# A transformer chain on one Trainium2 core: the prologue cut into steps of 512 tokens, its sine products on ScalarE, and section 1's loads placed inside section 0

## The chip, the core and the metric

The kernel runs on one NeuronCore of a Trainium2 chip. The metric is the device time of one execution in microseconds (us); the profiled execution's span is the time from its first instruction to its last. TensorE (PE) does the matmuls, VectorE (DVE), ScalarE (ACT) and GpSimd (POOL) the rest, and SyncE (SP) issues most DMAs.

## The reference, cut to what matters

Four layers follow each other on x of shape (2, 1024, 256). What the change touches is the first layer and the beginning of the second, and the small hyper network of the fourth.

```python
# layer 0: a rotation inside each group of four features, angles per batch element
out = stack([x0*ct + x1*st, -x0*st + x1*ct, x2*cp + x3*sp, -x2*sp + x3*cp])
# layer 1
emb = silu(sin_emb(timestep)) @ W_ada + b_ada
scale, shift = split(emb)
x = layernorm(src) * (1 + scale) + shift
q, k, v = x @ Wq + bq, x @ Wk + bk, x @ Wv + bv        # 16 heads of 16
scores = q k^T / 4 + attention_bias                     # bias: (2, 16, 1024, 1024) float32
probs = softmax(where(src_mask, -inf, scores))
x = x + (probs v) @ Wo + bo;  then a feed-forward block
# layer 2: an adapter with an expert matrix chosen per batch element
# layer 3: a style from a hyper network, then a routed mixture of 8 experts, top 2
hyp = relu(se @ hyp_w1 + hyp_b1) @ hyp_w2 + hyp_b2
sty = relu(hyp @ sty_w1 + sty_b1) @ sty_w2 + sty_b2
gamma = softplus(first half of sty)
```

## The kernel before

All five engines run programs written out by hand, with semaphores between them. There are three stages: the prologue (to about 84 us), attention (to about 635 us), and the feed-forward, adapter, routing and expert stage.

**Prologue.** x is loaded with tokens on the partitions into `xraw`, 1 MB per batch element. DVE rotates 8 tiles of 128 tokens at a time: for each of four features, a product with a sine into `rot` (L1355, L1357) and a fused product with the cosine and sum (L1356, L1358). It then takes statistics (L1360, L1363), adds epsilon, waits for ScalarE's square root (`deviation`, L1086), and normalises (L1379). The rotated and normalised tokens are `xm`. TensorE transposes them in units "t" of 512 tokens by 128 features (L676); ScalarE applies the conditional scale and shift (`ada`) on the way to `XT` (L1105). Then come units "qk" (L687: 128 features of queries or keys by 512 tokens) and "v" (L692: two tiles of values). The list `ring` sets the order of the units; unit r uses PSUM bank r mod 6, and waits until unit r-6 has been taken out of it. Before, `ring` is four t units of batch 0, its 8 qk and 4 v units, and the same for batch 1 (the v units behind the first four qk units of each batch).

Each qk unit is split in a high and a low part: ScalarE writes the rounded value (`parts[x % SB][:, 0]`, L1115, semaphore `hi_done`), DVE the rest (L1394, `lo_done`). SP stores both parts, 512 KB, to DRAM (`q_parts`, `k_parts`; semaphores `st_parts`). There are SB = 5 such buffers, and unit x waits in ScalarE for the store of unit x-5. They lie in the places of bias tiles j = 3 to 7 of the attention stage.

The hyper network (5 steps of tiny matmuls in L655 to L664, each followed by a tiny ScalarE step in L1067 to L1076) stands in front of all of this on TensorE and ScalarE. POOL then computes the softplus together with ScalarE's Exp and Ln (L1080, L1082), and after it the choice of the adapter's expert matrix (L507 to L526, for both batch elements).

**Attention.** Four sections s (2 batch elements by 2 groups of 8 heads), in each 8 query tiles qt, in each 8 heads j. Section s reads queries and keys back from DRAM into `QF` (half s % 2), as `section_pieces`. Each (qt, j) needs a bias tile of 512 KB in `SC[:, j]`, loaded by `bias_tile` on SP once the transposes of the previous one are done (`tslot_done`). For odd j POOL adds the mask first (L537), for even j TensorE adds it (L706). TensorE multiplies queries by keys (L713), DVE adds the bias and takes the row maximum (L1423), POOL or ScalarE subtract it, TensorE transposes (L781), ScalarE takes the exponential (L1158), and TensorE multiplies by values (L724). Before, SP loads the pieces of sections 0 and 1 during the stores of the prologue, and those of sections 2 and 3 inside sections 1 and 2, one piece of 256 KB behind every second bias tile of qt 1 to 4 (`body` on SP).

On SP the prologue ends with

```python
for j in range(HPC - SB, HPC):
    k = (j - (HPC - SB) + 1) % SB
    sp.wait_ge(st_parts[k], 16 * len(range(k, 4 * SEC, SB)))
    bias_tile(0, 0, j)
```

that is, bias tiles 3 to 7 of the first query tile load when the last stores out of their places have landed. TensorE passes from prologue to attention at L696 to L700: it waits for all `lo_done`, all `v_done`, the fifth `hyp_ev` and the pieces of section 0.

Of the kernel before, what the change touches and what calls it, by code (L numbers as in the profile page):

```python
# [26 lines left out]
P = 128  # L27
B, S, D, H, HD = 2, 1024, 256, 16, 16
DC = D // P
N = B * S  # L30
# [5 lines left out]
BLK = 512  # L36
FF = 1024
# [69 lines left out]
def build(nc, a, out):  # L107
    ctx = ExitStack()
    with ctx:
# [81 lines left out]
        ada = carve(arena_pt, 2 * DC * B).rearrange("p (c b) -> p c b", b=B)  # L191
        parts = [SC[:, HPC - SB + (k + SB - 1) % SB, :].bitcast(F32R).rearrange("p (g t) -> p g t", t=BLK) for k in range(SB)]
# [80 lines left out]
        ld_x = [sem(f"ld_x{b}") for b in range(B)]  # L273
# [37 lines left out]
        units = []  # L311
        for s in range(SEC):
            units += [("qk", 4 * s + k) for k in range(4)]
            if s % DC == 0:
                units += [("v", 4 * (s // DC) + k) for k in range(4)]

        def qk_unit(x):
            s, key, n = x // 4, (x % 4) // 2, x % 2
            return s // DC, s % DC, key, (s // DC) * S + n * BLK


        half_units = len(units) // 2
        ring = [("t", g) for g in range(4)] + units[:half_units] + [("t", g) for g in range(4, 8)] + units[half_units:]
# [18 lines left out]
        def _(sp):  # L342
# [6 lines left out]
            xv = a["x"].rearrange("b (t p) d -> b p t d", p=P)  # L349
# [10 lines left out]
            load(xraw[:, QT:2 * QT, :], xv[1], ld_x[1])  # L360
            for k, n in enumerate(("wq", "wk", "wv")):
                load(w_qkv[k], a[n].rearrange("(c p) n -> p c n", p=P), ld_w)
# [24 lines left out]

            sp.wait_ge(ld_m0, 16)
            for j in range(HPC - SB):
                bias_tile(0, 0, j)  # L390
            for x in range(4 * SEC):
                _, c, key, t0 = qk_unit(x)
# [4 lines left out]
                if 0 <= s < DC and third >= 0:  # L397

                    for k in range(SB):
                        sp.wait_ge(st_parts[k], 16 * len(range(k, 4 * s + 4, SB)))  # L400
                    if s == 1:
                        sp.wait_ge(xt_done, 2 * NT // 4)
                    load_pieces(s, 4, 3 * third, 3)
            for j in range(HPC - SB, HPC):
                k = (j - (HPC - SB) + 1) % SB
                sp.wait_ge(st_parts[k], 16 * len(range(k, 4 * SEC, SB)))
                bias_tile(0, 0, j)

            def body(s, qt):
                i = s * QT + qt  # L410
                for j in range(HPC):
# [4 lines left out]
                    if isinstance(qt, int) and 1 <= s < SEC - 1 and 1 <= qt <= 4 and j % 2 == 0:  # L416

                        if qt == 1 and j == 0:
                            sp.wait_ge(qk_done, s * TPS)
                        load_pieces(s + 1, 2, 4 * (qt - 1) + j // 2, 1)  # L420
# [10 lines left out]
            for s in range(SEC):  # L431
                peel = 5 if 1 <= s < SEC - 1 else 1
# [44 lines left out]
        def _(pool):  # L477
# [5 lines left out]
            pool.wait_ge(ld_x[1], 16)  # L483
# [7 lines left out]
            pool.wait_ge(hyp_ev, 5)  # L491
            g = sty[:, 0:2, :].rearrange("p c b -> p (c b)")
            link(ts(hyper[:, 16:20], g, 0.0, -2.0, ALU.max, ALU.mult))
            tt(hyper[:, 20:24], g, hyper[:, 16:20], ALU.add).then_inc(sp_in, 1)
            link(ts(hyper[:, 36:40], g, 0.0, None, ALU.max))
            pool.wait_ge(sp_exp, 1)
            ts(hyper[:, 28:32], hyper[:, 24:28], 1.0, None, ALU.add).then_inc(sp_in, 1)
            pool.wait_ge(sp_exp, 2)
            link(tt(g, hyper[:, 36:40], hyper[:, 32:36], ALU.add))
# [1287 lines left out]
```

## Time and profile before

| | |
|---|---|
| time, median of 3 runs | 1177.95 us (1176.52 to 1182.12) |
| time of the profiled execution | 1178.27 us |
| its span | 1176.4 us |
| mean granted TensorE clock | 0.956 of full speed |
| busy: PE, ACT, DVE, POOL | 1064.2, 766.8, 702.1, 625.3 us |
| moved by DMA | 240.72 MB, mean 205 GB/s |

The time is taken outside the chip's profile and is 1.87 us longer than the span of the same execution. Starts in the rows below are counted from the start of the span.

### The profile page before, as it was taken

How to read it: one execution, taken by the hardware profiler on the slowest of the kernel's cores; microseconds unless marked ns; L12 is line 12 of the kernel's file. 1: busy time of each engine (PE TensorE's matmuls, PEld its weight loads, DVE VectorE, ACT ScalarE, POOL GpSimd, SP SyncE). 2: the span in 40 equal slices, each digit the busy share in tenths (PEclk: the TensorE clock that was granted, in tenths of full speed). 3: DMA queues.
4: the chain of work that ended last, by engine and by line, in shares of the span. 5: the costliest groups of instructions: out<-in, count | busy, mean ns of one | idle time of the engine just before them, and what ended most of it. 6: DMA issues, size and time to landing. Idle time of an engine off the chain costs nothing.

```text
span 1176.4 us, 27194 instructions
## 1 busy us (share of the span) xinstructions
PE 1064.2 (90%) x10235; PEld 855.2 (73%) x10360; DVE 702.1 (60%) x1371; ACT 766.8 (65%) x1433; POOL 625.3 (53%) x470
## 2 busy tenths in 40 slices
PE   2988999999999999989999899998529999999995
PEld 2546777777776777767777557656529999999995
DVE  6735656665665666646663206437567787878872
ACT  3446888888887888868884233252217778787872
POOL 3836777789999777857781000000024545454533
PEclk9998999999999999989999999998658999999998
DMA  8498777799789887887770000010365777878752
GB/s 261 138 401 314 254 258 262 262 331 333 277 264 297 306 312 256 276 289 258 256 252 2 1 0 1 1 36 1 119 206 183 233 236 223 248 214 252 206 141 27
DMA packets 107238, 240.72 MB, mean 205 GB/s; under 512 B 14848, under 2 KB 55808, under 8 KB 107136
## 3 DMA queue, kind: packets, MB, share of 16 engines
q1 hardware_dynamic: 96032, 222.57, 55.3%
q0 software_dynamic: 11104, 16.71, 6.9%
q8 instruction: 74, 1.21, 0.4%
q14 instruction: 28, 0.23, 0.1%
HBM read 218.20 MB, written 18.94 MB: 202 GB/s over the span
## 4 chain that ended last, share of the span: by engine, by line
PE 73%; POOL 10%; DVE 6%; issue 4%; DMA 4%; ACT 2%; SPq 0%; DVEq 0%; POOLq 0%; ACTq 0%
PE ps L1007 22%; PE ps L781 16%; PE ps L724 8%; PE ps L713 6%; POOL arena_b L537 6%; PE ps L879 5%; PE ps L886 3%; PE ps L706 3%; POOL arena_b L544 3%; PE ps L687 2%; PE ps L855 1%; POOL MN L488 1%; DMA k_parts<-arena_b 1%; PE ps L838 1%; DVE tail L1465 1%
## 5 line engine op out<-in xcount | busy, mean ns | idle before, releaser
L1423 DVE CUSTOM_DVE_ANT_0 arena_b<-ps,arena_b 128x1024 f32<-128x1024 f32 x256 | 304.1, 1223 | 212.4 <-PE ps L713 192.0
L1158 ACT ACTIVATE arena_pt<-ps 128x512 f32<-128x512 f32 x512 | 282.9, 599 | 71.4 <-PE ps L781 71.2
L537 POOL TENSOR_TENSOR arena_b<-arena_b,MN 128x1024 f32<-128x1024 f32 x128 | 274.1, 2141 | 13.5 <-DMA arena_b<-in_fside 11.9
L781 PE MATMUL ps<-consts,arena_b 128*128 128x128 f32 x2048 | 269.1, 279 | 0.6 <-POOL arena_b L544 0.6
L781 PEld LDWEIGHTS ps<-consts,arena_b 128*128 128x128 f32 x2048 | 226.2, 142 | 32.3 <-issue 26.8
L544 POOL TENSOR_SCALAR arena_b<-arena_b,rowmax 128x1024 f32<-128x1024 f32 x128 | 143.5, 1121 | 109.8 <-DVE rowmax L1423 109.3
L1144 ACT ACTIVATE arena_b<-arena_b,rowmax 128x512 f32<-128x512 f32 x256 | 186.3, 728 | 16.2 <-DVE rowmax L1423 16.2
L609 POOL DMA_INDIRECT out_rows<-ysb,ctxT x46 | 90.0, 1957 | 124.2 <-DVE ysb L1712 114.2
L724 PE MATMUL ps<-arena_pt,V 128*32 128x128 f32 x4096 | 139.0, 277 | 0.7 <-DVE ctxq L1410 0.7
L724 PEld LDWEIGHTS ps<-arena_pt,V 128*32 128x32 f32 x4096 | 104.7, 110 | 46.8 <-issue 46.4
L594 POOL DMA_DIRECT2D out_rows<-arena_qk x1 | 0.8, 794 | 222.0 <-ACT arena_pt L1227 222.0
L1007 PE MATMUL ps<-hsTh,EW1h 128*128 128x256 f32 x368 | 107.5, 292 | 3.8 <-ACT eh L1298 2.2
L1007 PE MATMUL ps<-hsTh,EW1l 128*128 128x256 f32 x368 | 105.5, 287 | 0.0
L1007 PE MATMUL ps<-hsTl,EW1h 128*128 128x256 f32 x368 | 105.4, 287 | 0.0
L1007 PE MATMUL ps<-EW2l,ehh 128*128 128x256 f32 x368 | 104.2, 283 | 0.0
L1007 PE MATMUL ps<-EW2h,ehh 128*128 128x256 f32 x368 | 104.2, 283 | 0.0
L1007 PE MATMUL ps<-EW2h,ehl 128*128 128x256 f32 x368 | 104.2, 283 | 0.0
L1297 ACT ACTIVATE ehh<-ps,ctxT 128x256 fp32r<-128x256 f32 x184 | 94.6, 514 | 14.2 <-PE ps L1007 14.2
L713 PE MATMUL ps<-QF 64*128 64x512 f32 x512 | 95.3, 451 | 9.2 <-DVE rowmax L1423 9.2
L1298 ACT ACTIVATE eh<-ps,ctxT 128x256 f32<-128x256 f32 x184 | 96.0, 522 | 0.0
L1699 DVE TENSOR_TENSOR ehl<-eh,ehh 128x2048 fp32r<-128x2048 f32 x23 | 52.7, 2293 | 55.8 <-ACT eh L1298 55.8
L713 PEld LDWEIGHTS ps<-QF 64*128 64x128 f32 x512 | 38.8, 188 | 64.9 <-issue 50.4
(235 smaller groups left out, 1755.2 us busy)
## 6 DMA issues: line engine op xcount, KB each, us to landing
arena_b<-in_fside SPq DMA_DIRECT2D x256, 512.0 KB, 4.6
arena_b<-in_e_w SPq DMA_DIRECT2D x46, 1024.0 KB, 5.7
q_parts<-arena_b SPq DMA_DIRECT2D x8, 512.0 KB, 6.9
k_parts<-arena_b SPq DMA_DIRECT2D x8, 512.0 KB, 9.0
QF<-q_parts SPq DMA_DIRECT2D x8, 512.0 KB, 6.8
QF<-k_parts SPq DMA_DIRECT2D x8, 512.0 KB, 10.6
QF<-q_parts SPq DMA_DIRECT2D x16, 256.0 KB, 5.3
QF<-k_parts SPq DMA_DIRECT2D x16, 256.0 KB, 5.1
```

The costliest lines, as they stand in the source:

```text
L537: tt(SC[:, j, :], SC[:, j, :], m.rearrange("p a k -> p (a k)"), ALU.add).then_inc(masked, 1)
L544: ts(SC[:, j, :], SC[:, j, :], -1.0, rowmax[:, j:j + 1], ALU.mult, ALU.add).then_inc(sub_even, 1)
L609: pool.indirect_dma_start(out=out[:, :], out_offset=bass.IndirectOffsetOnAxis(ap=now_s[k][:, h:h + 1], axis=0), in_=ysb[k][:, h, :], in_of ...
L713: last = mm(ps[:, 2 * hb + half, :], QS[s % 2][part, m, qt * P:(qt + 1) * P], KS[s % 2][part, m, half * BLK:(half + 1) * BLK], start=hb == ...
L724: last = mm(ps[32 * r:32 * r + 32, 7, 2 * P:3 * P], V[:, b * QT + kb, v0:v0 + 32], PT[:, e, r, kb * P:(kb + 1) * P], start=kb == 0, stop=k ...
L781: last = pe.transpose(ps[:, 4 + g % TBANKS, t * P:(t + 1) * P], SC[:, j, half * BLK + t * P:half * BLK + (t + 1) * P], ident)
L1007: last = mm(dst, x, y, start=t == 0, stop=t == len(terms) - 1)
L1144: go(part, part, ACT.Identity, bias=rowmax[:, j:j + 1], scale=-1.0).then_inc(sub_odd, 1)
L1158: go(PT[:, e, r, half * BLK:(half + 1) * BLK], ps[:, 4 + (16 * i + 2 * j + half) % TBANKS, :], ACT.Exp, scale=-1.0).then_inc(exp_done, 1)
L1297: go(ehh[k % 2][:, f, :], bank, ACT.Relu, bias=eb1[k][:, f:f + 1])
L1298: go(eh[:, f, :], bank, ACT.Relu, bias=eb1[k][:, f:f + 1]).then_inc(up_evA, 1)
L1423: v.tensor_tensor_reduce(out=SC[:, j, :], in0=ps[:, 2 * (j % 2):2 * (j % 2) + 2, :].rearrange("p a k -> p (a k)"), in1=SC[:, j, :], scale= ...
```

## The change

x is loaded in four pieces of 512 tokens (`x_half`), and rotation, statistics and normalisation run per piece (`rotate(n)`, `normalise(n)`). The sine products move to ScalarE (`times_sin(n)`), into 16 separate tiles `xs`; DVE keeps the fused products with the cosine. The ring is ordered so that the units of a piece follow its transposes, with a section's units now alternating between queries and keys per piece, and pieces 2 and 3 are prepared on DVE between the units. The five steps of the hyper network are placed behind five of the units on TensorE and ScalarE; softplus is placed between the two halves of POOL's expert choice, and takes Exp and a biased Ln in one go in ScalarE's program behind unit v 6. ScalarE loads the square root's table right behind Silu, by a dummy operation. The mask's scaling is spread over eight units. The loads on SP are reordered, and ada's matmuls wait for their weights alone. On SP, section 1's pieces leave the prologue and are loaded inside section 0 like those of the later sections, and bias tiles 3 to 5 are issued between the last stores.

```diff
-            load(consts[:], a["consts"], ld_c)
+            def x_half(n):
+                b, h = divmod(n, 2)
+                load(xraw[:, HT4 * n:HT4 * n + HT4, :], xv[b][:, HT4 * h:HT4 * h + HT4, :], ld_x[n])
...
             load(small[:, 0:4], a["angles"], ld_c)
             load(ids[:], a["ids"], ld_c)
-            load(xraw[:, 0:QT, :], xv[0], ld_x[0])
+            load(consts[:], a["consts"], ld_c)
+            x_half(0)
+            load(w_ada, a["w_ada"].rearrange("(c p) n -> p c n", p=P), ld_ada)
             load(cols[:], a["cols"], ld_c2)
-            load(w_ada, a["w_ada"].rearrange("(c p) n -> p c n", p=P), ld_c2)
+            x_half(1)
+            for k, n in enumerate(("wq", "wk", "wv")):
+                load(w_qkv[k], a[n].rearrange("(c p) n -> p c n", p=P), ld_w)
+            x_half(2)
             load(rows, a["rows"], ld_c2)
+            x_half(3)
             load(pack64[:], a["pack64"], ld_c2)
...
+        ring = []
+        for b in range(B):
+            c0, c1, t, v0 = 8 * b, 8 * b + 4, 4 * b, 4 * b
+            ring += [("qk", c0), ("qk", c0 + 1), ("t", t + 2), ("t", t + 3), ("v", v0), ("v", v0 + 1),
+                     ("qk", c0 + 2), ("qk", c0 + 3), ("v", v0 + 2), ("v", v0 + 3), ("qk", c1), ("qk", c1 + 1)]
+            if b == 0:
+                ring += [("t", 4), ("t", 5)]
+            ring += [("qk", c1 + 2), ("qk", c1 + 3)]
+        ring = [("t", 0), ("t", 1)] + ring
+        HYPER_AT = [AT["qk", 1], AT["t", 3], AT["v", 0], AT["qk", 2], AT["qk", 3]]
...
+            def late_tile(j):
+                k = (j - (HPC - SB) + 1) % SB
+                sp.wait_ge(st_parts[k], 16 * len(range(k, 4 * SEC, SB)))
+                bias_tile(0, 0, j)
...
-                if 0 <= s < DC and third >= 0:
+                if s == 0 and third >= 0:
                     for k in range(SB):
                         sp.wait_ge(st_parts[k], 16 * len(range(k, 4 * s + 4, SB)))
                     load_pieces(s, 4, 3 * third, 3)
+                if x >= 4 * SEC - SB + 2:
+                    late_tile(x - (4 * SEC - SB + 2) + HPC - SB)
+            for j in range(HPC - 2, HPC):
+                late_tile(j)
...
-                    if isinstance(qt, int) and 1 <= s < SEC - 1 and 1 <= qt <= 4 and j % 2 == 0:
+                    if isinstance(qt, int) and s < SEC - 1 and 1 <= qt <= 4 and j % 2 == 0:
...
+            go(small[:, 158:159], cst(C_ONE, 1), ACT.Sqrt)
+            def times_sin(n):
+                act.wait_ge(ld_x[n], 16)
+                src = xraw[:, HT4 * n:HT4 * n + HT4, :].rearrange("p t (g f) -> p (t g) f", f=4)
+                for f in (0, 2):
+                    sin = small[:, 64 + f + n // 2:65 + f + n // 2]
+                    go(xs[n][f], src[:, :, f + 1], ACT.Identity, scale=sin)
+                    go(xs[n][f + 1], src[:, :, f], ACT.Identity, scale=sin).then_inc(xs_done, 1)
...
+            times_sin(0)
+            times_sin(1)
             deviation(0)
             act.wait_ge(ld_w, 48)
             go(w_qkv[0], w_qkv[0], ACT.Copy, scale=0.25).then_inc(wq_scaled, 1)
             act.wait_ge(ada_done, 1)
...
+                if r in HYPER_AT:
+                    hyper_out(HYPER_AT.index(r))
+                if (kind, x) == ("qk", 0):
+                    times_sin(2)
+                if (kind, x) == ("qk", 1):
+                    times_sin(3)
...
+            def rotate(n):
+                v.wait_ge(ld_x[n], 16)
                 for f in (0, 2):
-                    link(ts(rot, src[:, :, f + 1], sin, None, ALU.mult))
-                    link(stt(dst[:, :, f], src[:, :, f], cos, rot, ALU.mult, ALU.add))
...
+                    v.wait_ge(xs_done, 2 * n + f // 2 + 1)
+                    stt(dst[:, :, f], src[:, :, f], cos, xs[n][f], ALU.mult, ALU.add)
+                    last = stt(dst[:, :, f + 1], src[:, :, f + 1], cos, xs[n][f + 1], ALU.mult, ALU.subtract)
...
+            rotate(0)
+            normalise(0)
+            v.wait_ge(ld_c2, 16 * 3)
+            v.wait_ge(ada_mm, 1)
             for f in range(2 * DC):
                 last = ts(ada[:, f, :], ps[:, 6, B * f:B * f + B], ...
+            rotate(1)
+            normalise(1)
...
+                if (kind, x) == ("v", 0):
+                    rotate(2)
+                if (kind, x) == ("qk", 2):
+                    normalise(2)
+                if (kind, x) == ("v", 2):
+                    rotate(3)
+                if (kind, x) == ("qk", 4):
+                    normalise(3)
```

## Rows read from the trace of the kernel before

**Rows 1.** The chain that ended last, 0 to 140 us: start, us, what.

```profile
4.94 6.38 DMA pack<-in_pack
...
22.31 1.28 ACT L1082
...
25.60 2.69 DVE arena_qk L1379 x8
...
32.88 8.84 PE ps L687 x16
...
74.57 11.11 DMA k_parts<-arena_b
85.69 8.79 DMA arena_b<-in_fside
...
98.11 1.22 PE ps L713 x4
```

**Rows 2.** Timeline of DVE: start, us, line, operation, [idle before <-releaser].

```profile
9.06 0.68 DVE L1355 TENSOR_SCALAR tail<-arena_qk,small 128x512 f32<-128x512 f32 x1 [1.85 <-DMA arena_qk<-in_x]
9.77 1.12 DVE L1356 SCALAR_TENSOR_TENSOR arena_qk<-arena_qk,small,tail 128x512 f32<-128x512 f32 x1
...
16.58 2.71 DVE L1360 BATCH_NORM_STATS2 arena_pt<-arena_qk 128x6 f32<-128x256 f32 x8
...
20.09 0.60 DVE L1372 TENSOR_SCALAR arena_pt<-ps,cols 128x2 f32<-128x2 f32 x4
...
25.36 0.20 DVE L1377 RECIPROCAL small<-small 128x8 f32<-128x8 f32 x1 [4.60 <-ACT small L1086]
```

**Rows 3.** Timeline of ScalarE, prologue.

```profile
8.19 0.19 ACT L1063 ACTIVATE small<-small 128x2 f32<-128x2 f32 x1
...
25.24 0.61 ACT L1096 ACTIVATE arena_pt<-arena_pt 128x512 f32<-128x512 f32 x1
29.55 3.28 ACT L1105 ACTIVATE XT<-ps,arena_pt 128x512 f32<-128x512 f32 x4 [3.70 <-PE ps L676]
```

**Rows 4.** Timeline of POOL, prologue.

```profile
70.48 2.13 POOL L537 TENSOR_TENSOR arena_b<-arena_b,MN 128x1024 f32<-128x1024 f32 x1 [1.57 <-ACT MN L1092]
```

**Rows 5.** Timeline of TensorE: units of the prologue, and the start of attention.

```profile
41.55 7.07 PE L692 MATMUL ps<-arena_pt,XT 128*128 128x256 f32 x32
...
55.32 1.91 PE L676 MATMUL ps<-consts,arena_qk 128*128 128x128 f32 x16
59.93 8.80 PE L687 MATMUL ps<-XT,arena_pt 128*128 128x512 f32 x16 [2.70 <-issue]
...
75.47 7.03 PE L687 MATMUL ps<-XT,arena_pt 128*128 128x512 f32 x16
84.52 0.38 PE L706 MATMUL ps<-MN,id_bf 128*128 128x512 bf16 x1 [2.02 <-DVE arena_b L1394]
...
90.14 3.67 PE L781 MATMUL ps<-consts,arena_b 128*128 128x128 f32 x16
...
103.17 2.14 PE L781 MATMUL ps<-consts,arena_b 128*128 128x128 f32 x16
```

**Rows 6.** Windows: stretch, us, busy of five engines, PEclk, DMA share, GB/s.

```profile
10.00:20.00 10.00, 7.26 (x32) 6.83 (x32) 9.69 (x23) 0.95 (x4) 1.11 (x1) 1.00 0.93 274
...
70.00:80.00 10.00, 10.00 (x38) 6.90 (x37) 4.19 (x11) 1.78 (x3) 2.13 (x1) 1.00 1.03 399
...
92.00:93.00 1.00, 1.00 (x7) 1.00 (x6) 0.00 (x0) 0.60 (x1) 0.00 (x0) 0.50 1.03 420
```

**Rows 7.** Timeline of TensorE: one matmul of each query tile, sections 0 and 2.

```profile
206.94 0.27 PE L739 MATMUL ps<-consts,ctxq 128*128 128x128 f32 x1
223.38 0.27 PE L739 MATMUL ps<-consts,ctxq 128*128 128x128 f32 x1
...
391.76 0.27 PE L739 MATMUL ps<-consts,ctxq 128*128 128x128 f32 x1
408.20 0.27 PE L739 MATMUL ps<-consts,ctxq 128*128 128x128 f32 x1
```

More of the change, by code:

```diff
@@ L36 @@
 BLK = 512
+NX = N // BLK
+HT4 = BLK // P
 FF = 1024
@@ L490, in _ @@
             link = Chain(pool, pool_ch).link
[L491 to L499, printed above, removed]
-            ts(g, g, 1e-8, None, ALU.add).then_inc(hyp_ev, 1)
             pool.wait_ge(ld_ew, 16)
-            pool.wait_ge(ld_c2, 16 * 4)
+            pool.wait_ge(ld_c2, 16 * 3)
             pool.wait_ge(ids_done, 1)
@@ L688, in _ @@
                                   start=k == 0, stop=k == DC - 1)
+                    last.then_inc(proj_mm, 1)
                 else:
@@ L1092, in to_masked, with hyper_out @@
                 go(MN[:, t, :], MN[:, t, :], ACT.Copy, scale=MASKED).then_inc(mask_done, 1)
+            def hyper_out(step):
+                act.wait_ge(hyp_mm, step + 1)
+                if step == 0:
+                    act.wait_ge(ld_c2, 16 * 3)
+                    last = go(hyper[0:SUBD, 2:4], ps[0:SUBD, 7, 0:B], ACT.Copy)
+                elif step == 1:
+                    last = go(hyper[:, 4:6], ps[:, 7, 8:8 + B], ACT.Relu, bias=col("L3_cond_hyp_b1"))
+                elif step == 2:
+                    last = go(hyper[:, 6:8], ps[:, 7, 16:16 + B], ACT.Identity, bias=col("L3_cond_hyp_b2"))
+                elif step == 3:
+                    last = go(hyper[0:64, 8:10], ps[0:64, 7, 24:24 + B], ACT.Relu, bias=pack64[:, 1:2])
+                else:
+                    for c in range(4):
+                        last = go(sty[:, c, :], ps[:, 7, 32 + B * c:32 + B * c + B], ACT.Identity,
+                                  bias=col("L3_cond_sty_b2", c))
+                last.then_inc(hyp_ev, 1)
+            times_sin(0)
+            times_sin(1)
             deviation(0)
@@ L1097, in _ @@
             act.wait_ge(ada_done, 1)
-            p = 0
             for r, (kind, x) in enumerate(ring):
                 bank = ps[:, r % RING, :]
+                for n, unit in ((1, ("qk", 0)), (2, ("qk", 2)), (3, ("qk", 4))):
+                    if (kind, x) == unit:
+                        deviation(n)
                 if kind == "t":
@@ new lines, in _ @@
+            rotate(0)
+            normalise(0)
+            v.wait_ge(ld_c2, 16 * 3)
+            v.wait_ge(ada_mm, 1)
+            for f in range(2 * DC):
+                last = ts(ada[:, f, :], ps[:, 6, B * f:B * f + B], col("L1_cond_b_ada", f), 1.0 if f < DC else None,
+                          ALU.add, *([ALU.add] if f < DC else []))
+            link(ts(bq4[:], cols[:, COL_AT["L1_cond_bq"]:COL_AT["L1_cond_bq"] + DC], 0.25, None, ALU.mult))
+            v.engine_nop().then_inc(ada_done, 1)
```

210 lines of the change are left out of this document (92 added, 118 removed).

## The prediction, made before the change was run

> **What bounds the kernel now.** I read the chain that ended last first, from the start to 140 us, because the change touches only the prologue and the entry into attention; then the timelines of DVE, ScalarE and TensorE over the same stretch, then windows for the clock and the DMA share, and last one recurring matmul as a ruler for the attention period.
>
> The reader is to see four pieces. Up to 28.3 us nothing large runs on TensorE: it waits for the landing of the last of the `ld_c2` loads, runs the hyper network with ScalarE, ScalarE then loads three tables, and only then does the square root release the normalisation [rows 1]. DVE had the variance ready at 20 us and stood 4.60 us for that root [rows 2]. From 32.88 to 82.50 TensorE is the chain: units of 1.76 us, back to back but for a 2.70 us gap between the batches [rows 1, 5]. At the end of the prologue the chain changes to DMA: a store of keys takes 11.11 us and the bias tile behind it 8.79 us, at a DMA share of 1.03, which is full [rows 1, 6]. So the third pair of heads starts at 98.11, though the transposes ahead of it ended at 93.8 [rows 1, 5]. After that, attention runs at a steady 16.44 us a query tile [rows 7], which the change leaves alone.
>
> **The change, part by part.**
>
> *Up to the first qk unit.* The constants go third in SP's queue instead of first; I allow 0.3 us for the two small loads ahead of them (no row; 0 to 1). ScalarE was through with Silu at 8.38 [rows 3], so at 8.7. The square root's table load of 1.28 us and a tiny operation follow: 10.2. x's first 512 tokens are half of what had landed by 9.06 [rows 2], so they don't decide. A sine product is 128x256: between half of 0.61 us and 0.61 [rows 3]; I take 0.42, nearer to the half with a fixed part. Four end at 11.9, the first two at 11.0. DVE's fused product on half the width costs between 0.56 and 1.12 us [rows 2]; I take 0.60, since DVE ops of this size are mostly stream: the four end at 13.4. Statistics to variance took 3.51 us for 8 tiles [rows 2], 1.85 for four: 15.3. The root finds its table loaded and ScalarE idle: with the reciprocal 0.5 us, and four normalisations are half of 2.69 [rows 1]: the tokens are ready at 17.1, against 28.3.
>
> The next wait is new in its place. `ada` still waits for `pack`, which now stands behind all of x and the projection weights: 3.85 MB ahead of it instead of 2.0 MB, both from the shapes. It landed at 11.3 before [rows 1]; 1.85 MB more at 274 GB/s [rows 6] gives 18.0. Behind that wait on DVE stand `ada` (0.76 us with bq) and `rotate(1)`. Then ScalarE scales two t units, 0.82 us each [rows 3], and the first qk unit starts at 20.5 instead of 32.88: 12.4 us earlier. Bounds: 10 and 13.5.
>
> *From the first qk unit to the last.* Units at the full clock: 16 qk at 1.76 us, 8 v at 1.77, 6 remaining t at 0.48 [rows 5]; the hyper network's eight tiny matmuls, now between them, are 16 records of about 0.12 us like those of the transposes, 1.9. Sum 28.1 + 14.1 + 2.9 + 1.9 = 47.0 us. To that come waits: TensorE stops at the second and third hyper step and at t units 2 and 3, because ScalarE has the sine products of pieces 2 and 3 and the table-free hyper steps in its queue behind them; and the clock has to rise. Before, the same stretch had one gap of 2.70 and lost 1.8 us at each of two slow starts: 8.84 and 8.80 against 7.03 [rows 1, 5]. I take 3.0 for both together (bounds 1.8, one slow start, and 7). So 50.0 us, and the last qk unit ends at 70.5 instead of 82.50: 12.0 us earlier.
>
> The cover for what I cost at nothing: DVE has, in these 50 us, 16 splits, 8 value units and three pieces to prepare; at no more than 1.12 each [rows 2] and 6.0 a piece that is 45. ScalarE has 16 splits and 6 scalings at 0.82, 8 products at 0.42, 8 mask scalings at about 1.2 (twice 0.61), three table loads and small things: 38. Neither is the bound on the average; without that cover each us of excess is a us. DMA has 16 stores and 8 pieces of 512 KB, 12.6 MB in 50 us, 252 GB/s, against 399 shown with the queues full [rows 6]. POOL's expert choice ended at 68.9 [rows 4], behind the hyper network; its first half no longer waits for that, so I leave its end at 66 to 69, and the mask add of tile 1, 2.13 us, before the 73 us at which DVE wants it.
>
> *Into attention.* The 2.02 us from last matmul to first mask matmul [rows 5] stay: 72.5 instead of 84.52. Section 1's eight loads, 4.2 MB, 10.5 us at 399 GB/s, are gone from the queue in front of the last stores, so these land some 3 to 5 us after issue instead of 11.11. Tile 3 is released by the store of unit 11, and can be asked for at about 69; with a loading time like the 8.79 of [rows 1] at worst it is there at 78, and the mask is added by 80; it is wanted 7 us after the start. I expect it well ahead of the worst case. Then the third pair follows the transposes at once: 4.1 us less (98.11 against 94.0). The clock also stood at 0.50 (1.2 GHz) in that tile, first after the entry and again after the stall: 16 transposes took 3.67 instead of 2.14 [rows 5, 6]. The second of these goes: 1.2 us, a bit less than one such difference. Sum 5.3 (bounds: 0 if the tile is still late, 6).
>
> *Section 0 with section 1's pieces.* SP issues 16 pieces of 256 KB behind every second bias tile; what is queued behind each is the next bias tile, for which DVE or POOL wait. Section 2 does the same already: 16.44 us a query tile with pieces (408.20 less 391.76), 16.44 without (223.38 less 206.94) [rows 7]. Zero, covered by the bias tiles' lead; if the cover fails it is the rival below.
>
> **Sum.** 12.0 + 5.3 = 17.3 us off the profiled execution's 1178.27: 1161.0. That execution lies 0.3 above the median of the runs, so I say 1161.
>
> **A rule weighed against this.** The row says that after 2.70 us of idle TensorE, four qk units cost 8.80 instead of 7.03 [rows 5]. The Trainium skill, "TensorE: Matmul & The Clock Gate", Part 1: The HAM clock gate, says the default state is throttled and activity releases it, at two levels only. The row agrees. By it a prologue of short bursts would not get out of the lower level before the bursts join up: 1164 to 1167 instead of 1161, the first rival here.
>
> **The rivals.**
>
> *Slow clock and stops early on.* Between 17 and 34 us the units come in bursts (two t, two qk, two t, one v, one v), each behind ScalarE or DVE. If three or four of them are slow starts at 1.8 us each, or the hyper steps stop TensorE for longer, 6 to 8 us are lost instead of 3: 1164 to 1167. For it: both starts before were slow. Against: much of the loss lies beside ScalarE's work, which would make TensorE wait anyway.
>
> *The first tile still waits.* SP now issues tiles 3 to 5 between the last stores and each blocks SP for an older store; if stores still take about 11 us, the tiles come as late relative to the start as before, and 5.3 falls away: 1166. For it: the first three tiles and the stores share the queue. Against: a third of the bytes is gone.
>
> *The stores hold the ring.* Unit x waits for the store of x-5, and section 0's pieces, 4.2 MB, pass between the stores of units 5 to 8. If that stops ScalarE for 8 us more: 1169 to 1171. Against: 252 of 399 GB/s.
>
> *It goes better.* Waits cost 1.8 and the first tile, having no value matmuls for its first heads, catches up 2 us: 1154 to 1158.
>
> *Slower than before.* The pieces in section 0 push the bias tiles late. At 1.1 us for each of 16 pieces all the gain is gone; at 1.45 us it is slower by over 5.9: 1184. Against it stand the two equal periods of [rows 7].
>
> **How the numbers follow.** The forecast (1158 to 1164) 0.57, slow clock and stops 0.20, first tile still late 0.09, stores 0.05, better 0.07, slower 0.02. From 1156 to 1167 leaves out the stores' case, the slower one and about half of the better one, some 0.11. About 0.5%, 5.9 us, is what a measurement here can tell from no change: faster 0.95 (all but the slower case and part of the stores' case), same 0.03, slower 0.02.
>
> **What would show it.** First qk unit at 20 to 21 us (if 23: the front is mis-sized); TensorE's last qk unit at 70 to 71 with about 3 us idle between; clock rows at 0.50 or units of 3.5 us beyond 26 us would speak for the first rival; third pair of heads 9 to 10 us behind the first, not 13.6; periods of 16.4 in section 0 with pieces. Wrong would make it a longer wait of ScalarE on `st_parts`, a DVE that is late with pieces 2 or 3, or a POOL whose expert choice ends after 71.

## The result, and the profile after

The changed kernel takes 1166.47 us (median of four runs, 1165.75 to 1167.78), the kernel before 1177.69 (median of four): the medians lie 11.2 us apart. The ratio is 0.9899, 95% interval 0.9872 to 0.9926, or some 11.9 us less, between 8.7 and 15.1. The profiled execution after is 1165.75, with a span of 1163.9; against the profiled execution before, whose span is 1176.4, that is 12.5 us. The forecast was 17.3 off, 1161.0, so 4.8 us are to be found. The median lies inside 1156 to 1167, by 0.5 us, and outside the forecast's own 1158 to 1164: it stands where the first rival put it.

The timeline of TensorE after (start, us, line, operation, [idle before <-releaser]; the transposes of the tokens are L700, the qk units L709, the hyper steps L675 to L688, the mask matmul L731, the heads L738, the attention transposes L806) answers to [rows 1, 5]:

```profile
18.21 1.97 PE L700 MATMUL ps<-consts,arena_qk 128*128 128x128 f32 x8 [6.08 <-DVE arena_qk L1419]
21.04 5.27 PE L709 MATMUL ps<-XT,arena_pt 128*128 128x512 f32 x8 [0.87 <-ACT XT L1143]
...
28.58 0.38 PE L678 MATMUL ps<-ctxT 64*128 64x2 f32 x2 [1.04 <-ACT ctxT L1115]
...
32.65 0.38 PE L681 MATMUL ps<-ctxT 128*128 128x2 f32 x2 [1.76 <-ACT ctxT L1117]
...
65.56 7.03 PE L709 MATMUL ps<-XT,arena_pt 128*128 128x512 f32 x16
74.61 0.38 PE L731 MATMUL ps<-MN,id_bf 128*128 128x512 bf16 x1 [2.02 <-DVE arena_b L1449]
...
80.31 2.90 PE L806 MATMUL ps<-consts,arena_b 128*128 128x128 f32 x16
...
83.57 0.73 PE L738 MATMUL ps<-QF 64*128 64x512 f32 x4
...
87.75 0.73 PE L738 MATMUL ps<-QF 64*128 64x512 f32 x4 [0.95 <-DVE rowmax L1478]
```

The first transposes stand at 18.21 where they stood at 28.33, the first qk unit at 21.04 instead of 32.88, the last one ends at 72.59 instead of 82.50, and the third pair of heads comes 8.96 us behind the entry into attention, not 13.59. After the first qk units TensorE stops twice, 1.04 and 1.76 us, both times for a hyper step of ScalarE.

ScalarE after, the same columns: two of the sine products at the start, the first scaling, then the last of the eight products in the ring and what follows it.

```profile
9.85 0.73 ACT L1098 ACTIVATE arena_pt<-arena_qk,small 128x256 f32<-128x256 f32 x1
10.49 0.73 ACT L1099 ACTIVATE arena_pt<-arena_qk,small 128x256 f32<-128x256 f32 x1
...
19.42 1.57 ACT L1143 ACTIVATE XT<-ps,arena_pt 128x512 f32<-128x512 f32 x2 [2.81 <-PE ps L700]
...
30.38 0.74 ACT L1099 ACTIVATE arena_pt<-arena_qk,small 128x256 f32<-128x256 f32 x1
31.02 1.43 ACT L1143 ACTIVATE XT<-ps,arena_pt 128x512 f32<-128x512 f32 x2
32.35 0.25 ACT L1117 ACTIVATE ctxT<-ps,cols 128x2 f32<-128x2 f32 x1
```

Products start 0.64 us apart (10.49 less 9.85), not 0.42. The hyper step at 32.35 is a quarter of a microsecond long, but it stands behind four products and two scalings, and TensorE's 1.76 us of idle end with it.

VectorE (DVE) after, the first piece of x, against [rows 2]:

```profile
11.38 0.68 DVE L1402 SCALAR_TENSOR_TENSOR arena_qk<-arena_qk,small,arena_pt 128x256 f32<-128x256 f32 x1 [4.12 <-ACT arena_pt L1099]
...
16.34 1.81 DVE L1419 TENSOR_SCALAR arena_qk<-arena_qk,arena_pt,small 128x256 f32<-128x256 f32 x4
18.08 0.58 DVE L1427 TENSOR_SCALAR arena_pt<-ps,cols 128x2 f32<-128x2 f32 x4
```

It stands 4.12 us for the first two products. `ada` at 18.08 has no idle time ahead of it, so `pack` was there by then.

The chain of waits after at the end of the prologue (start, us, what), where [rows 1] had 11.11 and 8.79:

```profile
69.03 5.54 DMA q_parts<-arena_b
...
76.08 8.03 DMA arena_b<-in_fside
84.18 2.15 POOL arena_b L555
```

The two chains show different stores. That of [rows 1] is unit 11's: it took 11.11 us before and takes 9.4 in the changed kernel. This one is unit 12's: 10.6 before, 5.54 now, and the three stores behind it take 4.8, 5.6 and 7.5. So the last four are about halved and unit 11's hardly is. The bias tile that DVE needs last (tile 5) takes 8.03 us: it lands at 84.11, 9.5 us after the entry, and holds the fourth pair for 0.95 us.

The ruler of [rows 7] (one matmul of each query tile) in the kernel after, at its second, third and last tile:

```profile
110.19 0.27 PE L764 MATMUL ps<-consts,ctxq 128*128 128x128 f32 x1
...
126.63 0.27 PE L764 MATMUL ps<-consts,ctxq 128*128 128x128 f32 x1
...
612.55 0.27 PE L764 MATMUL ps<-consts,ctxq 128*128 128x128 f32 x1
```

And in the kernel before, at the last tile:

```profile
627.25 0.27 PE L739 MATMUL ps<-consts,ctxq 128*128 128x128 f32 x1
```

The period is 16.44 with section 1's pieces in section 0. At the last tile the changed kernel is 14.70 us ahead (627.25 less 612.55); at the end of the span 12.5. So 2.2 us are given back after attention, in code that the change doesn't touch.

### The profile page after: what moved, and what is told of

Same layout as the page of the kernel before. It is cut to its first block, busy times and chain, and to the rows that moved or that the text cites. A ratio compares the mean times of both kernels' runs of the same rounds, so it can differ in the third digit from the quotient of the medians.

```text
span 1163.9 us, 27099 instructions
## 1 busy us (share of the span) xinstructions
PE 1060.3 (91%) x10235; PEld 851.0 (73%) x10360; DVE 698.2 (60%) x1375; ACT 776.6 (67%) x1452; POOL 623.2 (54%) x469
## 4 chain that ended last, share of the span: by engine, by line
PE 73%; POOL 10%; DVE 7%; issue 4%; ACT 3%; DMA 2%; SPq 0%; DVEq 0%; POOLq 0%; ACTq 0%
PE ps L1032 22%; PE ps L806 15%; PE ps L749 8%; POOL arena_b L555 6%; PE ps L738 5%; PE ps L904 5%; PE ps L911 3%; PE ps L731 3%; POOL arena_b L562 3%; PE ps L709 2%; PE ps L880 1%; PE ps L863 1%; POOL MN L508 1%; DVE tail L1520 1%; PE ps L1024 1%
## 5 line engine op out<-in xcount | busy, mean ns | idle before, releaser
L806 PE MATMUL ps<-consts,arena_b 128*128 128x128 f32 x2048 | 266.8, 277 | 0.8 <-POOL arena_b L562 0.6
L806 PEld LDWEIGHTS ps<-consts,arena_b 128*128 128x128 f32 x2048 | 224.0, 141 | 32.5 <-issue 27.0
L1189 ACT ACTIVATE arena_b<-arena_b,rowmax 128x512 f32<-128x512 f32 x256 | 186.5, 729 | 15.1 <-DVE rowmax L1478 15.1
L738 PE MATMUL ps<-QF 64*128 64x512 f32 x512 | 94.8, 448 | 6.6 <-DVE rowmax L1478 6.6
L621 POOL DMA_INDIRECT hs<-h_rows,ctxT x46 | 59.1, 1285 | 48.0 <-DVE ctxT L1732 28.2
```

The source lines that it names most:

```text
L738: last = mm(ps[:, 2 * hb + half, :], QS[s % 2][part, m, qt * P:(qt + 1) * P], KS[s % 2][part, m, half * BLK:(half + 1) * BLK], start=hb == ...
L806: last = pe.transpose(ps[:, 4 + g % TBANKS, t * P:(t + 1) * P], SC[:, j, half * BLK + t * P:half * BLK + (t + 1) * P], ident)
L1189: go(part, part, ACT.Identity, bias=rowmax[:, j:j + 1], scale=-1.0).then_inc(sub_odd, 1)
```

## The experiments

Each time below is a median beside runs of the kernel before on the same chip (1179.8 to 1180.8 us there), so between kernels ratios are to be compared; stages are those of the profiled execution.

**The move of section 1's loads alone.** The kernel before, with only the loads moved:

```diff
-                if 0 <= s < DC and third >= 0:
+                if s == 0 and third >= 0:
...
-                    if isinstance(qt, int) and 1 <= s < SEC - 1 and 1 <= qt <= 4 and j % 2 == 0:
+                    if isinstance(qt, int) and s < SEC - 1 and 1 <= qt <= 4 and j % 2 == 0:
```

> The kernel before with section 1's eight pieces taken out of the prologue and loaded inside section 0; nothing else. Theory (the two parts are separate terms: the queue of section 1's pieces is what made the first bias tiles late): first mask matmul of attention stays at 84.5 us, the third pair of heads starts 9 to 10 us behind it instead of 13.6, and the time falls by 4 to 5.5 us, to about 1173. Rival (the bias tiles wait for the landing of the last stores in any case): third pair still 13 us behind, time within 1 us of before. Second rival (pieces in section 0 make bias tiles late): the query tile's period in section 0 rises above 16.44 us and the time above before's.

1173.5 us, ratio 0.9946 (0.9924 to 0.9968). TensorE at the entry:

```profile
82.61 0.59 PE L706 MATMUL ps<-MN,id_bf 128*128 128x512 bf16 x2 [1.81 <-DVE arena_b L1394]
...
91.33 0.73 PE L713 MATMUL ps<-QF 64*128 64x512 f32 x4
```

The bias tile in its chain of waits:

```profile
82.75 4.87 DMA arena_b<-in_fside
```

The third pair comes 8.7 us behind the entry, and the second tile's ruler at 117.12, 34.5 behind it instead of 40.2: the move alone is worth 5.7 us there, counted from the entry. The stall of [rows 1, 5] was section 1's loads in front of the stores and the bias tile: unit 11's store, which went out at 74.57 behind them and took 11.11, goes out at 68.6 and takes 7.0, and the bias tile lands 5.0 behind the entry instead of 10.0. Of these 5.0, 3.9 are the tile's shorter landing and 1.0 its earlier issue. (The entry itself is 1.9 earlier; four qk units took 7.13 in place of 8.84 in this execution, which the move can't do.)

**The prologue alone.** The kernel after with section 1's loads back where they were:

```diff
-                if s == 0 and third >= 0:
+                if 0 <= s < DC and third >= 0:
...
-                    if isinstance(qt, int) and s < SEC - 1 and 1 <= qt <= 4 and j % 2 == 0:
+                    if isinstance(qt, int) and 1 <= s < SEC - 1 and 1 <= qt <= 4 and j % 2 == 0:
```

> The changed kernel with section 1's pieces put back into the prologue, behind the stores of units 9 to 11; all else stays changed. Theory (separate terms): first mask matmul at 74.6 us as in the changed kernel, third pair 13 to 14 us behind it, time about 1171, that is 4 to 5 us above the changed kernel. Rival (the pieces would also hold the stores and through the five buffers the units): first mask matmul 2 to 5 us later than 74.6 as well, time 1173 to 1176. Second rival (the move is worth nothing in the new prologue, because its stores land in time anyway): time within 1 us of the changed kernel.

1174.08 us, ratio 0.9962 (0.9946 to 0.9978). Its queue of DMA issues on SP:

```profile
67.15 1.90 SPq L354 DMA_DIRECT2D QF<-q_parts  x3
69.09 0.59 SPq L354 DMA_DIRECT2D q_parts<-arena_b  x1
```

ScalarE at the last split:

```profile
78.47 0.69 ACT L1152 ACTIVATE arena_b<-ps,cols 128x512 fp32r<-128x512 f32 x1 [3.50 <-DMA q_parts<-arena_b]
```

Its chain of waits:

```profile
74.71 13.75 DMA k_parts<-arena_b
88.48 7.09 DMA arena_b<-in_fside
```

TensorE at its entry into attention:

```profile
80.24 1.01 PE L733 MATMUL ps<-MN,id_bf 128*128 128x512 bf16 x2 [6.10 <-DVE arena_b L1451]
```

The rival that I had named is what happened, and more of it than I said: the entry comes 5.6 us later, at 80.24 instead of 74.61, and TensorE stands 6.10 us before it. ScalarE can't write the next split until the older store has left its buffer, and the older stores are late for two reasons. Unit 10's is late in SP's order: SP stands 7.0 us for unit 7's store, which its program wants landed ahead of section 1's pieces, then issues three pieces, so that unit 10's store goes out at 69.09 and not at 62.1; it takes no longer than in the changed kernel (9.3 against 9.9), and ScalarE waits 3.50 us for it before unit 15. Unit 8's takes 14.0 instead of 12.4 and costs ScalarE 2.05 at 72.76. The stores of units 12 and 13, behind section 1's bytes, take 13.3 and 13.75 us instead of 5.54 and 4.8, and the late bias tiles wait for such stores. The ruler stands at 121.65: the shorter prologue alone is worth 3.1 us there (from 124.73), the move alone 5.7, both together 14.5. With the pieces back in place, a shorter prologue has the same bytes and waits in a shorter stretch, and gives most of its gain back there. In the medians this is not so clear: the ratios of the two come to 4.5 and 6.4 us, together 10.9, and with their intervals that can't be told from the 11.9 of both changes.

**Products earlier in ScalarE's order.** Pieces 2 and 3 where ScalarE was idle:

```diff
             go(w_qkv[0], w_qkv[0], ACT.Copy, scale=0.25).then_inc(wq_scaled, 1)
+            times_sin(2)
...
-                if (kind, x) == ("qk", 0):
-                    times_sin(2)
-                if (kind, x) == ("qk", 1):
+                if (kind, x) == ("t", 1):
                     times_sin(3)
```

> The changed kernel with the sine products of pieces 2 and 3 moved in ScalarE's order into two of its idle stretches: piece 2 behind the scaling of the query weights, piece 3 behind the first two t units, instead of behind qk units 0 and 1. Theory (TensorE's stops of 1.04 and 1.76 us at the second and third hyper step come from ScalarE's queue, where products at 0.64 us each stand ahead of the steps): both stops nearly go, last qk unit ends at 69.5 to 70.5 instead of 72.6, time 2 to 3 us below the changed kernel. Rival (the stops are the slow clock's or DVE's: piece 2 comes late or the units stay slow): last qk unit within 0.8 us of 72.6, no difference in time.

1162.28 us, ratio 0.9869 (0.9837 to 0.9901). TensorE:

```profile
20.66 6.50 PE L709 MATMUL ps<-XT,arena_pt 128*128 128x512 f32 x8 [0.87 <-ACT XT L1144]
...
28.32 0.38 PE L678 MATMUL ps<-ctxT 64*128 64x2 f32 x2
...
30.46 0.28 PE L681 MATMUL ps<-ctxT 128*128 128x2 f32 x2
```

Both stops are gone: no idle time stands before the two hyper steps. The last qk unit ends at 70.3 instead of 72.59, the ruler stands at 107.51 instead of 110.19. The slow start stayed, and in this execution was longer (6.50). The time fell a little more than the 2 to 3 us expected (3.8 from the changed kernel's median on the same chip, which the next experiment gives), but one of the four runs took 1167.34.

**The changed kernel once more,** without an edit, for the 2.2 us after attention.

> The changed kernel once more, for a second profile. From the one matmul of the last query tile that serves as ruler to the end of the span the kernel before took 549.15 us and the changed one 551.35, though nothing there is changed. Theory (chance: where the clock's rises fall in the feed-forward and routing stages): this profile shows another value, between 549 and 552, with a different split over the stretches. Rival (the change costs 2 us there): 551.3 again within 0.3, with the same stretches longer.

1166.1 us, ratio 0.9886 (0.9858 to 0.9915). The first long FFN stretch on TensorE, in the kernel before:

```profile
650.90 15.60 PE L879 MATMUL ps<-arena_pt,arena_qk 128*128 128x512 f32 x32 [3.94 <-ACT arena_pt L1189]
```

In the first profile of the kernel after:

```profile
636.20 16.89 PE L904 MATMUL ps<-arena_pt,arena_qk 128*128 128x512 f32 x32 [3.94 <-ACT arena_pt L1234]
```

In the profile of the move alone, whose code after attention is that of the kernel before:

```profile
643.82 16.76 PE L879 MATMUL ps<-arena_pt,arena_qk 128*128 128x512 f32 x32 [3.94 <-ACT arena_pt L1189]
```

In the repeat:

```profile
638.49 15.70 PE L904 MATMUL ps<-arena_pt,arena_qk 128*128 128x512 f32 x32 [3.94 <-ACT arena_pt L1234]
```

From the last tile's ruler to the end of the span: 549.15 before, 551.35 after, 548.96 after once more. Against before, the first profile of the changed kernel is 1.3 behind from this stretch on, 1.9 at the router's first matmuls and 2.25 at the second expert; the second profile stays within 0.2 all along. The profile of the move alone falls behind at the same three places, by 1.2, 2.2 and 2.3. The clock bears on it. A window of 40 us around the stretch (us, busy of five engines, granted clock, DMA share, GB/s), in the first profile after:

```profile
605.30:645.30 40.00, 33.58 (x332) 25.18 (x332) 16.10 (x44) 16.05 (x30) 3.98 (x3) 0.91 0.01 2
```

The same window before:

```profile
620.00:660.00 40.00, 33.59 (x335) 25.33 (x335) 16.12 (x44) 16.39 (x31) 3.99 (x3) 0.96 0.01 1
```

The repeat shows 0.96 in the same place, the move alone 0.91. From the last ruler to the end the twelve profiles of this document fall apart: eight at 548.9 to 549.4, three at 551.4 to 551.5 (the changed kernel, the move alone, and the kernel with all products on VectorE), one at 547.5. So the loss isn't of the change: the old code shows it too. The repeat ended no earlier than the first profile all the same, because it lost elsewhere: 0.8 more at the first tile, and 1.9 between the rulers of the first two tiles of the fourth section (24.62 instead of 22.73, a stretch that takes 22.3 to 25.1 in the twelve profiles). One profile can't place 2 us.

**All sine products on VectorE.**

```diff
+                for f in (0, 2):
...
+                    ts(xs[n][f], src[:, :, f + 1], sin, None, ALU.mult)
+                    last = ts(xs[n][f + 1], src[:, :, f], sin, None, ALU.mult)
+                link(last)
...
-            times_sin(0)
-            times_sin(1)
```

> The changed kernel with all sine products back on VectorE, per piece of 512 tokens, into the same tiles; ScalarE has none. Theory (ScalarE's products cost more than they save: at the front they stand behind two table loads, later ahead of the hyper steps): VectorE starts on piece 0 at about 7.4 us instead of 11.4, first transposes at 15.5 to 16.5 instead of 18.2, TensorE's stops in the middle nearly go, last qk unit at 68.5 to 70, time 3 to 5 us below the changed kernel. Rival (VectorE becomes the bound: 1.6 us more for each of four pieces on the engine whose pieces the units wait for): t units 4 to 7 wait for it, last qk unit at 72.5 or later, time not below the changed kernel.

1163.6 us, ratio 0.9852 (0.9829 to 0.9875). VectorE:

```profile
7.39 0.45 DVE L1396 TENSOR_SCALAR arena_pt<-arena_qk,small 128x256 f32<-128x256 f32 x1
7.75 0.44 DVE L1397 TENSOR_SCALAR arena_pt<-arena_qk,small 128x256 f32<-128x256 f32 x1
...
17.68 0.60 DVE L1428 TENSOR_SCALAR arena_pt<-ps,cols 128x2 f32<-128x2 f32 x4 [2.40 <-DMA pack<-in_pack]
```

ScalarE near the end of its prologue:

```profile
69.13 0.69 ACT L1148 ACTIVATE arena_b<-ps,cols 128x512 fp32r<-128x512 f32 x1 [2.04 <-DMA q_parts<-arena_b]
```

A product costs VectorE 0.36 from start to start, and it begins at 7.39, not 11.38: the first transposes come at 15.33. Then the wait for `pack`, which the prediction had named and the changed kernel doesn't show, appears: 2.40 us, so the first qk unit gains only 1.1 (19.94). The stops in the middle are gone and the last qk unit ends at 70.3, just outside the 68.5 to 70 expected. In this execution a store then held ScalarE for 2.04, the entry followed the last qk unit by 3.1 instead of 2.0, and the ruler stood at 110.58, no better than after. The median is better than this execution (1167.19) by 3.6, and 2.2 of it are the loss after attention of the last experiment; how much of the wait for the store is the edit's stays open.

**Products that read contiguous features.** The product reads x's features in four contiguous quarters in place of every fourth one. The products are then of the wrong features: the kernel leaves out the right rotation and serves only to price the read.

```diff
-                src = xraw[:, HT4 * n:HT4 * n + HT4, :].rearrange("p t (g f) -> p (t g) f", f=4)
+                src = xraw[:, HT4 * n:HT4 * n + HT4, :].rearrange("p t d -> p (t d)").rearrange("p (f c) -> p c f", f=4)
```

> The changed kernel with ScalarE's sine products reading 256 features in a row instead of every fourth one; the products are taken of other features, all else is the same work. Theory (a read with a step of 16 bytes is what makes a 128x256 product start 0.64 us after the one before, against 0.61 us for 128x512 in a row): 0.40 to 0.45 us apart. Rival (the price is fixed, or that of the per-partition scale): 0.64 again.

One execution, 1161.48 us. ScalarE:

```profile
9.88 0.49 ACT L1098 ACTIVATE arena_pt<-arena_qk,small 128x256 f32<-128x256 f32 x1
10.28 0.49 ACT L1099 ACTIVATE arena_pt<-arena_qk,small 128x256 f32<-128x256 f32 x1
```

0.40 from start to start, 0.49 each, where the strided read gives 0.64 and 0.73. One stop is gone, the other is 0.78; the last qk unit ends at 69.7. The estimate of 0.42 was right for a contiguous read, and these reads step by 16 bytes.

**Piece 0 on VectorE, the others early on ScalarE.** The edits of two kernels above, for piece 0 and for pieces 2 and 3.

```diff
-            times_sin(0)
             times_sin(1)
...
+            times_sin(2)
...
+                if n in (0,):
...
+                        ts(xs[n][f], src[:, :, f + 1], sin, None, ALU.mult)
```

> The changed kernel with piece 0's sine products on VectorE, piece 1's on ScalarE as soon as the square root's table is loaded, and those of pieces 2 and 3 in ScalarE's idle stretches as in the kernel with the products early. Theory (front and middle are separate terms): first transposes at 15.5 to 16.5, TensorE without a stop of over 0.5 us from the first qk unit on, last qk unit at 68 to 69, time about 2 us below the kernel with the products early, 1159 to 1161. Rival (the conditional scale, which waits for a late load, becomes the bound at the front): first qk unit at 20.5 as before, no gain over the kernel with the products early.

1159.14 us, ratio 0.9824 (0.9806 to 0.9843). All four runs (up to 1160.31) lie below all runs of either kernel (from 1161.09 and 1161.46). TensorE:

```profile
15.26 1.97 PE L700 MATMUL ps<-consts,arena_qk 128*128 128x128 f32 x8 [3.17 <-DVE arena_qk L1424]
18.88 6.13 PE L709 MATMUL ps<-XT,arena_pt 128*128 128x512 f32 x8 [1.64 <-ACT XT L1143]
```

VectorE:

```profile
16.61 0.60 DVE L1432 TENSOR_SCALAR arena_pt<-ps,cols 128x2 f32<-128x2 f32 x4 [1.40 <-DMA pack<-in_pack]
```

The last qk unit ends at 68.15 and the ruler stands at 105.20, 5.0 ahead of the changed kernel. `pack` holds VectorE for 1.40.

**The hyper network whole, ahead of the units.**

```diff
+            for step in range(5):
+                hyper_mm(step)
             for r, (kind, x) in enumerate(ring):
...
-                if r in HYPER_AT:
-                    hyper_mm(HYPER_AT.index(r))
```

ScalarE's five steps (`hyper_out`) move in the same way, behind `deviation(0)`.

> The changed kernel with the hyper network's five steps in one go ahead of the ring on TensorE and ScalarE, behind piece 0's square root. Theory (placed between the units the steps save their own 5 us chain at the front and cost 2.8 us of stops and 2 us of matmuls): first transposes 3 to 4 us later than 18.2, the two stops gone, last qk unit 0.5 to 2 us later than 72.6, time 0 to 2 us above the changed kernel. Rival (the whole gain of the front comes from moving the hyper network): 5 us or more above.

1168.13 us, ratio 0.9894 (0.9875 to 0.9913). TensorE:

```profile
20.50 0.37 PE L675 MATMUL ps<-ctxT 32*64 32x2 f32 x2 [7.05 <-DMA ctxT<-in_sty_w]
...
28.36 5.64 PE L711 MATMUL ps<-XT,arena_pt 128*128 128x512 f32 x8 [0.87 <-ACT XT L1145]
```

The hyper network's weights are last in the queue now and land at 20.5; nothing can go until then. The first qk unit comes at 28.36, 7.3 later than after, and the last ends at 76.5, 3.9 later. Both are worse than I expected, because I had costed the steps and not their weights. In the changed kernel these landings lie beside work; from this profile, placing the hyper network between the units is worth 3.9 us at the last qk unit. The time shows less: 1168.13 is within the 0 to 2 us above the changed kernel that I expected, and the two ratios (0.9894 and 0.9899) can't be told apart.

**`pack` and the rows loaded behind piece 1,** in the kernel with piece 0 on VectorE:

```diff
             x_half(1)
+            load(pack64[:], a["pack64"], ld_c2)
+            load(rows, a["rows"], ld_c2)
...
-            load(rows, a["rows"], ld_c2)
             x_half(3)
-            load(pack64[:], a["pack64"], ld_c2)
```

> The kernel with piece 0's products on VectorE and the others early, with the two small loads that the conditional scale waits for (pack and rows) issued behind the second piece of x instead of behind the fourth. Theory (the 1.40 us for which VectorE waits on pack at 16.6 us is a term of its own now that the normalisation ends at 15.2): the wait goes, first qk unit at 17.3 to 17.8 instead of 18.88, time 1 to 1.5 us lower, about 1158. Rival (the scale then waits for the query weights or for ScalarE's products, whose stretch is filled): first qk unit within 0.4 us of 18.9, no gain.

1159.42 us, ratio 0.9830 (0.9808 to 0.9852). ScalarE:

```profile
14.91 0.76 ACT L1098 ACTIVATE arena_pt<-arena_qk,small 128x256 f32<-128x256 f32 x1 [0.78 <-DMA arena_qk<-in_x]
...
17.52 1.42 ACT L1143 ACTIVATE XT<-ps,arena_pt 128x512 f32<-128x512 f32 x2
```

`ada` runs at 15.16 without a wait, but the first qk unit stays (18.99): ScalarE had begun piece 2's products, whose x now lands later, and the scaling of the first t units stands behind them. One wait took the place of another.

**Bias tiles 3 to 5 issued behind all stores,** on top of the last kernel:

```diff
-                if x >= 4 * SEC - SB + 2:
-                    late_tile(x - (4 * SEC - SB + 2) + HPC - SB)
-            for j in range(HPC - 2, HPC):
+            for j in range(HPC - SB, HPC):
                 late_tile(j)
```

> The same kernel, with bias tiles 3 to 5 of the first query tile issued behind all stores again, as in the kernel before, instead of between them. Theory (the order on SP matters little now, because the queue is full either way and the stores go out up to 1 us earlier): from the first mask matmul to the ruler matmul of the second query tile within 1 us of the kernel without this edit, time within 1 us. Rival (issuing the tiles between the stores is what removes the first tile's wait): third pair of heads 2 us or more later relative to the first, time 2 to 4 us higher.

1158.86 us, ratio 0.9818 (0.9796 to 0.9841). TensorE:

```profile
69.90 0.59 PE L729 MATMUL ps<-MN,id_bf 128*128 128x512 bf16 x2 [1.80 <-DVE arena_b L1452]
...
79.87 0.73 PE L736 MATMUL ps<-QF 64*128 64x512 f32 x4 [0.49 <-DVE rowmax L1481]
```

From entry to ruler 35.76 (to 105.66), against 35.52 without the edit: the order of these issues makes no difference that shows (0.24). The last two kernels and the one with piece 0 on VectorE can't be told apart in time.

## Why the prediction was right and where it was wrong

The direction held, and so did the two main mechanisms, the shorter front and the stall behind section 1's loads; the gain was 12.5 in the profiled execution and not 17.3. The terms, predicted and measured, with the repeat of the changed kernel beside them:

| step | predicted | measured | short by | repeat |
|---|---|---|---|---|
| up to the first qk unit | -12.4 | -11.84 | 0.6 | -12.29 |
| from it to the end of the last | +0.4 (50.0 us) | +1.93 (51.55 us) | 1.5 | +2.15 |
| last qk unit to entry | 0 | 0.0 | 0 | -0.22 |
| entry to the ruler of the second tile | -5.3 | -4.63 | 0.7 | -3.80 |
| attention, with the pieces in section 0 | 0 | -0.16 | -0.2 | +1.75 |
| after attention | 0 | +2.2 | 2.2 | -0.19 |
| sum | -17.3 | -12.5 | 4.8 | -12.6 |

What comes back in both profiles is the 1.5 to 1.8 between the units and the 0.7 to 1.5 at the first tile. The two rows on attention and after it change from one execution to the next. Whether the change is worth some 12.5 us or the 14.7 that it was ahead at the last tile, the ratios don't decide (11.9 us less; 13.4 with the repeat's runs, between 10.0 and 16.8).

**Up to the first qk unit.** The size nearly held, the order of the waits in part. The forecast had the tokens ready at 17.1 and `pack` last, at 18.0. The tokens were ready at 18.15, 17.70 in the repeat, where this row shows at `ada`:

```profile
17.96 0.60 DVE L1427 TENSOR_SCALAR arena_pt<-ps,cols 128x2 f32<-128x2 f32 x4 [0.26 <-DMA pack<-in_pack]
```

So the two ended almost together, and which was last is a matter of the execution. The first two products ended at 11.22 as against 11.0, though ScalarE had begun 0.35 earlier than I allowed: a product cost half as much again as I took (0.64 for 0.42). Statistics to variance took 2.02 for 1.85. The four normalisations took 1.81; the repeat and all other kernels with this prologue show 1.38 there, so that part is of this execution. One term the sum left out: ScalarE's scaling waits for the first transposes (until 19.42), and the eight took 1.97 us where the next eight took 1.09. The contiguous read brings the first transposes to 17.36, products on VectorE to 15.33.

**From the first to the last qk unit.** This is the step that failed by its size: "I take 3.0 for both together". The work was 47.0; 51.55 leaves 4.6 where 3.0 were taken: 1.7 of one slow start (5.27 for two units that cost 3.5 at the pace of the last four, 7.03) and 2.8 of the two stops. The stops were named, behind sine products in ScalarE's queue, but they had no price of their own; the four products and the two scalings ahead of the second of them took 3.9 us (28.42 to 32.35), 3.3 by the forecast's own prices. Those at the later t units, named as well, didn't come. Taking the products out of that place took the stops away (the kernel with products earlier), and so did making them cheaper, in part (the contiguous read).

On the slow start: the granted clock column stands at 1.00 from the beginning of the trace until its first recorded change, so at 21 us I don't rely on it, and infer the low clock from the durations. The kernel before supports this: it has two groups of four qk units of the same length (8.84 and 8.80), and the column shows 1.00 in the first and 0.56 to 0.59 in the second. At the entry it does show: 0.50, which is 1.2 GHz, while TensorE waited for VectorE.

```profile
76.00:77.00 1.00, 0.00 (x0) 0.00 (x0) 1.00 (x3) 0.00 (x0) 0.00 (x0) 0.50 1.01 352
```

**Into attention.** The stall ahead of the third pair went (the move alone shows it, and shows it isn't the prologue's doing), for 3.9 of the 4.1: the third pair now follows the transposes by 0.4. The clock's share was 0.7 of 1.2, as the first sixteen transposes still took 2.90, not 2.14. From the third pair to the ruler nothing changed, 26.62 both times. Two details of the forecast missed. Unit 11's store took 9.4 us, not 3 to 5, so tile 3 was asked for at 73.24 instead of 69; it landed at 78, just in time. And the tile that came last was tile 5, asked for at 76.08 and there at 84.11: its 8.03 us are near the 8.79 that I had called the worst case. In the repeat a bias tile was asked for at 82.13 and landed at 87.88, and 1.5 of the 5.3 were lost there: the rival "the first tile still waits" isn't wholly gone.

**Section 0 with the pieces: zero,** as predicted; the rival "slower" had no part in it.

**After attention.** The prediction holds no term for it. The 2.2 us are chance, tied to the clock in the first FFN stretch by 1.3 of them: the repeat doesn't show them, and the move alone shows them in the old code. For the rest I have only the places.

**The rivals.** "Slow clock and stops early on" named the mechanism of the largest miss of the change itself, and its time of 1164 to 1167 is where the profiled execution lies; but the time came there partly by luck: of its 6 to 8 us only 4.6 were lost, and 0.6 of the front, 0.7 of the first tile and 2.2 of chance were added. Of its two halves the longer stops came; the three or four slow starts didn't. There was one, and beyond 26 us no unit took 3.5, although TensorE still stopped twice. "The stores hold the ring" isn't seen in the changed kernel (one wait of 0.40 us on a store), but is what happens when the loads aren't moved. That is also what the sum had hidden: it adds the prologue and the first tile as two gains, and by the rulers of single profiles they are worth 3.1 and 5.7 alone and 14.5 together.

## What to carry to other kernels

When a stretch gets shorter, count the bytes that must pass in it and the waits in the order of the engine that issues them: with section 1's loads left in it, the shorter prologue gave most of its gain back at its end, in part because a store stood on SP behind a wait that had nothing to do with it. Work given to an idle engine must also be placed in its order: a quarter-microsecond step that TensorE waits for stood behind four products (2.6 us) that nothing needed yet, while the same engine was idle earlier. Two microseconds at the far end of one profile are not the change's until the same program, or an older one with the same code there, has been profiled beside it.

## What the runs showed of the hardware

A read that steps by 16 bytes costs ScalarE more than a contiguous one: 128x256 in fp32 is 0.64 us from start to start instead of 0.40, some 0.9 ns more for each element of a row. VectorE does the same strided product at 0.36. The Trainium skill, "Advanced Engine Details and Errata", SBUF Cachelines, says that accesses that each fall on a new 16-byte line pay a penalty; ScalarE's rows agree, with 0.24 us here.

VectorE's price for a contiguous read of that size wasn't run.

The stores of units 12 and 13 took 5.54 and 4.8 us with section 1's loads moved away, and 13.3 and 13.75 with them in place, in kernels that otherwise were the same. It fits a store that stands behind what was issued ahead of it; no run takes that apart.

The same code after attention took 548.9 to 549.4 us in eight profiles and 551.4 to 551.5 in three. In these three the first FFN stretch took 16.76 to 16.89 us, and the granted clock around it was 0.91; in the kernel before and in the repeat it took 15.60 and 15.70, at 0.96.
